# Row maxima of eleven units in each later batch split between ScalarE and VectorE

### Which function is being tuned?

```python
q, k, v = proj(Wq, bq), proj(Wk, bk), proj(Wv, bv)     # [B, L, 16, 8]
scores = einsum('bqhd,bkhd->bhqk', q, k) / scale + bias
attn = softmax(scores, axis=-1)                        # 1,024 keys to a query
out = einsum('bhqk,bkhd->bqhd', attn, v)
```

### What does the change do?

In batches 1 to 3, in the units listed in SHARED_AT (half, k), the max unit that is taken there, 24 units ahead, is computed as in the lead. GpSimd negates the first 512 key columns of a slot twice in a batch; a third matmul adds them to the second bank, so that it holds b - a; ScalarE takes its positive part between the unit's two exponentials; VectorE adds it to the first bank and takes the row extreme in one pass over 512 columns. In the last batch the units of half 7 are left out, since no max unit is taken there.

```diff
+SHARED_AT = [(3, 0), (3, 1), (3, 15), (4, 0), (4, 1), (4, 2), (4, 3), (7, 0), (7, 1), (7, 2), (7, 3)]
+SHARED_IN_BATCH = len(SHARED_AT)
...
+def shared(b, h, k):
+
+    return b > 0 and (h, k) in SHARED_AT and (h < HALVES - 1 or b < B - 1)
...
+def shared_number(b, h, k):
+
+    return (b - 1) * SHARED_IN_BATCH + SHARED_AT.index((h, k))
...
+def max_number(b, h, k):
+
+    return (b * HALVES + h) * PAIRS + k + LEAD
...
+        part_excess = sb("part_excess", [128, 2, 512])
+        part_sum = sb("part_sum", [128, 2, 512], BF16)
...
-            def max_half(b, h, k, kh):
+            def max_half(b, h, k, kh, in_two):
...
-                                      k_stack[rows, slot, head // 2, kh * 512:(kh + 1) * 512], start=True, stop=True)
-                if kh == 1:
+                                      k_stack[rows, slot, head // 2, kh * 512:(kh + 1) * 512], start=True,
+                                      stop=(kh == 0 or not in_two))
+                if kh == 1 and not in_two:
                     mm.then_inc(max_ready, 1)
+
+            def max_difference(b, h, k):
+
+                slot, head, qt = h // 2, max_head(k), k // HPS
+                q0 = (h % 2) * HALF + qt * 128
+                rows = slice(head % 2 * TILE, head % 2 * TILE + BIAS_END)
+                nc.tensor.matmul(max_slot(k)[:, 1, :], q_stack[rows, slot, head // 2, q0:q0 + 128],
+                                 k_minus[rows, head // 2, :], start=False, stop=True).then_inc(max_ready, 1)
...
+                        in_two = more and shared(b, h, k)
+                        if in_two:
+                            pe.wait_ge(minus_made, 2 * (2 * (b - 1) + (2 if h == HALVES - 1 else 1)))
                         for n in range(2):
                             if more:
-                                max_half(mb, mh, mk, n)
+                                max_half(mb, mh, mk, n, in_two)
                             wait_bank((b, h, "exp", 2 * k + n))
                             exp_half(b, h, k, n)
+                        if in_two:
+                            max_difference(mb, mh, mk)
...
                             nc.scalar.activation(probs[:, k, n, :], ring(b, h, "exp", 2 * k + n), ACT.Exp)\
                                 .then_inc(probs_ready, 1)
+                            if n == 0 and shared(b, h, k):
+                                act.wait_ge(max_ready, max_number(b, h, k) - LEAD + 1)
+                                i = shared_number(b, h, k)
+                                if i >= 2:
+                                    act.wait_ge(max_taken, max_number(b, h, k) - 1)
+                                nc.scalar.activation(part_excess[:, i % 2, :], max_slot(k + LEAD)[:, 1, :], ACT.Relu)\
+                                    .then_inc(part_ready, 1)
...
+            def take_shared(b, h, k):
+
+                mh, mk = ahead(h, k)
+                i = shared_number(b, h, k)
+                dve.wait_ge(part_ready, i + 1)
+                if i >= 2:
+                    dve.wait_ge(max_taken, max_number(b, h, k) - 1)
+                column = max_head(mk) * (HALF // 128) + mk // HPS
+                nc.vector.tensor_tensor_reduce(out=part_sum[:, i % 2, :], in0=max_slot(mk)[:, 0, :], in1=part_excess[:, i % 2, :],
+                                               scale=-1.0, scalar=FLOAT_MAX, op0=ALU.add, op1=ALU.min,
+                                               accum_out=neg_max[:, mh % 2, column:column + 1]).then_inc(max_taken, 1)
...
-                        if mh < HALVES:
+                        if shared(b, h, k):
+                            take_shared(b, h, k)
+                        elif mh < HALVES:
                             take_pair(b, mh, mk)
...
+            def negate_keys(b, slot, done, shifts, made):
+
+                pool.wait_ge(shift_lo, shifts)
+                pool.wait_ge(stack_loaded[slot], (b + 1 if slot > 0 else b) * 16 * 4)
+                pool.wait_ge(max_ready, done)
+                for odd in range(2):
+                    rows = slice(odd * TILE, odd * TILE + BIAS_END)
+                    if odd == 1:
+                        pool.wait_ge(minus_made, made + 1)
+                    nc.gpsimd.tensor_scalar(k_minus[rows, :, :], k_stack[rows, slot, :, 0:512], -1.0, None, ALU.mult)\
+                        .then_inc(minus_made, 1)
+                pool.wait_ge(minus_made, made + 2)
...
+                    if h == 2 and not first:
+                        negate_keys(b, 2, max_number(b - 1, HALVES - 1, 3) - LEAD + 1 if b > 1 else 0, b * HALVES + 4, 4 * (b - 1))
+                    if h == 6 and not first and not last:
+                        negate_keys(nb, 0, max_number(b, 4, 3) - LEAD + 1, b * HALVES + 8, 4 * (b - 1) + 2)
```

More of the change, by code:

```diff
@@ L285, in layer @@
         max_ready, max_taken = sem("max_ready"), sem("max_taken")
+        minus_made, part_ready = sem("minus_made"), sem("part_ready")
         lead_ready, excess_ready = sem("lead_ready"), sem("excess_ready")
```

### What does the profiler show before the change?

The page is one execution under the profiler, slowest core; times in us unless marked ns, Lnnn a source line. Parts: engine busy times, 40 slices in busy tenths (PEclk is TensorE's granted clock), DMA queues, the critical chain, the costliest instruction groups (busy, mean ns, idle before and its releaser), DMA issues.

```text
span 740.8 us, 12441 instructions
## 1 busy us (share of the span) xinstructions
PE 675.1 (91%) x4501; PEld 166.2 (22%) x4501; DVE 658.5 (89%) x824; ACT 597.7 (81%) x1144; POOL 194.6 (26%) x350
## 2 busy tenths in 40 slices
PE   8989999999999999999899999999899998899831
PEld 4322212221122221222222221222211121122120
DVE  5288999999999999999999999999999999996387
ACT  4478888888888888888888888898888888889900
POOL 2400120311002415450142414450142113330513
PEclk9558999999999999999999999999999999999965
DMA  2740003332041103342061103342051100000401
GB/s 69 184 113 2 16 16 100 100 93 67 16 115 51 30 16 101 101 101 58 16 143 51 31 17 100 101 100 59 17 115 52 44 2 17 16 16 16 121 21 29
DMA packets 39512, 45.13 MB, mean 61 GB/s; under 512 B 7950, under 2 KB 22421, under 8 KB 39452
## 3 DMA queue, kind: packets, MB, share of 16 engines
q1 hardware_dynamic: 38444, 44.02, 22.3%
q10 hardware_dynamic: 1008, 0.33, 0.2%
HBM read 21.60 MB, written 22.74 MB: 60 GB/s over the span
## 4 chain that ended last, share of the span: by engine, by line
PE 47%; DVE 45%; issue 4%; DMA 2%; ACT 1%; POOL 1%; POOLq 0%; SPq 0%; DVEq 0%; ACTq 0%
DVE neg_max L996 37%; PE psum L545 18%; PE psum L598 16%; PE psum L582 4%; DVE stats L1042 1%; PE psum L615 1%; PE psum L634 1%; ACT probs L949 1%; DVE denom L1015 1%; PE psum L726 1%; PE psum L694 1%; PE psum L727 1%; PE psum L654 1%; DMA denom<-head_outputs 1%; DVE amax L1065 1%
## 5 line engine op out<-in xcount | busy, mean ns | idle before, releaser
L996 DVE TENSOR_REDUCE neg_max<-psum 128x1 f32<-128x1024 f32 x488 | 577.6, 1216 | 32.7 <-PE psum L545 27.9
L949 ACT ACTIVATE probs<-psum 128x512 f32<-128x512 f32 x1024 | 534.1, 607 | 78.4 <-PE psum L582 78.1
L582 PE MATMUL psum<-q_stack,k_stack 53*128 53x512 bf16 x1024 | 331.6, 386 | 2.2
L545 PE MATMUL psum<-k_stack,q_stack 51*128 51x512 bf16 x976 | 290.2, 384 | 30.7 <-DVE neg_max L996 16.7
L598 PE MATMUL psum<-probs,v_stage 128*32 128x512 f32 x2048 | 273.4, 606 | 1.0 <-ACT probs L949 0.8
L545 PEld LDWEIGHTS psum<-k_stack,q_stack 51*128 51x128 bf16 x976 | 56.1, 94 | 340.8 <-DVE neg_max L996 268.2
L1323 POOL TENSOR_TENSOR shift_parts<-neg_max,zeros 128x16 bf16<-128x16 f32 x32 | 7.1, 222 | 389.0 <-DVE neg_max L996 372.4
L582 PEld LDWEIGHTS psum<-q_stack,k_stack 53*128 53x128 bf16 x1024 | 71.6, 93 | 85.1 <-ACT probs L949 80.1
L598 PEld LDWEIGHTS psum<-probs,v_stage 128*32 128x32 f32 x2048 | 40.4, 108 | 70.9 <-issue 56.6
L1350 POOL TENSOR_TENSOR v_stage<-v_full,bias_all 128x32 f32<-128x32 f32 x128 | 27.3, 254 | 5.8 <-DVE k_parts L1206 5.8
L867 ACT ACTIVATE rest<-psum 128x1024 bf16<-128x1024 bf16 (+2 forms) x6 | 4.5, 742 | 25.2 <-PE psum L645 25.2
(11 more groups left out here) (133 smaller groups left out, 351.3 us busy)
## 6 DMA issues: line engine op xcount, KB each, us to landing
head_outputs<-heads_sb SPq DMA_DIRECT2D x32, 256.0 KB, 2.0
q_stack<-query_rows SPq DMA_DIRECT2D x30, 192.0 KB, 4.6
k_stack<-key_rows_scratch SPq DMA_DIRECT2D x30, 192.0 KB, 5.4
query_rows<-q_parts SPq DMA_DIRECT2D x18, 256.0 KB
key_rows_scratch<-k_parts SPq DMA_DIRECT2D x18, 256.0 KB
x_res<-in_x SPq DMA_DIRECT2D x4, 512.0 KB, 7.2
x_in<-in_x SPq DMA_DIRECT2D x3, 512.0 KB, 4.3
numer<-head_outputs SPq DMA_DIRECT2D x3, 512.0 KB, 4.7
```

Source lines behind the costliest of these rows:

```text
L545: mm = nc.tensor.matmul(max_slot(k)[:, kh, :], q_stack[rows, slot, head // 2, q0:q0 + 128], k_stack[rows, slot, head // 2, kh * 512:(kh + ...
L582: nc.tensor.matmul(ring(b, h, "exp", 2 * k + n), k_stack[rows, slot, head // 2, kt * 128:(kt + 1) * 128], q_stack[rows, slot, head // 2, q ...
L949: nc.scalar.activation(probs[:, k, n, :], ring(b, h, "exp", 2 * k + n), ACT.Exp)\
L996: nc.vector.tensor_reduce(neg_max[:, h % 2, column:column + 1], max_slot(k), op=ALU.max, axis=AX.XY, negate=True).then_inc(max_taken, 1)
```

### How fast was the old version?

| | |
|---|---|
| device time, median of 3 runs | 745.16 us (744.57 to 745.41) |
| profiled execution, its own time | 742.62 us |
| its span | 740.8 us |
| busy TensorE / VectorE / ScalarE / GpSimd | 675.1 / 658.5 / 597.7 / 194.6 us |
| the chain that ended last, by engine | TensorE 47%, VectorE 45% |
| the largest line of that chain | the maxima on VectorE (L996), 37% |

### Did it help?

The edit hardly moved the run time (+0.34%).

The changed kernel took 745.95 us (median of 22 runs, 745.00 to 748.69) beside 743.83 us (741.99 to 746.46) for the kernel before, run with it: a ratio of 1.0034, with an interval of 1.0023 to 1.0045. The change makes the kernel slower by about a third of a per cent. The medians are 2.1 us apart, the lowest times 3.0 us.

The account below looks back on a forecast made before the run. VectorE sets the main loop's pace, ScalarE that of shared units; gains of 0.9 and 0.3 us less a 0.4 us loss make 0.8 us a batch, some 2 us in all: 743.0 us, 8 in 10 between 737.5 and 747.5.

Parts of the forecast that it names:

- a shared unit has three ScalarE passes, and taken by itself gains nothing: Main loop, 29 units: the Relu makes three ScalarE passes, 1.6 us, against 1.5 or 1.2 us before; ScalarE becomes the limit.
- the step from there to a gain: Halves 3 and 7: three score banks and two max slots smooth, ScalarE catches up; gains 0.9 and 0.3 us a batch.
- the loss in half 4: Around half 4: five shared units in succession, three with only 1.2 us before, lose 0.4 us a batch.
- the third matmul and the negations are hidden: Shared units: the added third matmul and the key negations on GpSimd were taken to be hidden.
- The other side that was named: Smoothing fails; about seven cheap half 4 units lose 0.4 us each; with Relu waits about 748 us; slower by over 0.2%: 0.28.

### Why was the prediction wrong?

**The main cause.** The Relu, which ScalarE has to make and VectorE has to wait for. With the Relu left out, and the third matmul and the key negations kept, the kernel took 735.57 us instead of 745.95. It costs in two ways.

The first is the wait: the 29 short passes took 12.5 us off VectorE's busy time and put 15.2 us of idle time in front of them. The Relu stands between a unit's two exponentials, so VectorE began no sooner than 1.12 us after the unit's first exponential had begun. At the first units of halves 3 and 7 VectorE takes up a unit 0.2 us after that exponential in the kernel before (274.94 and 275.14 us, 358.66 and 358.86 in batch 1); there the pass came 0.95 us late and saved 0.5. The second is ScalarE's load in half 4: a Relu that nobody reads, put into the kernel before at the same 29 units, lengthened half 4 by the same 0.60 us as the change and cost nothing in halves 3 and 7.

Of the 3.2 us that batches 1 to 3 took longer, half 4 has 1.8 (three times 0.60), half 3 1.0 (three times 0.34) and half 7 0.5 (twice 0.25), which is the whole within rounding.

**Right: a shared unit has three ScalarE passes, and taken by itself gains nothing.** A shared unit is one that is split between the two engines. Priced at 1.6 us, the interval measured 1.46 us (short passes at 278.50 and 279.96), against 1.5 us before where two statistics stand beside the reduction, and 1.2 us beside a small operation. So within a run of shared units little is won by the first kind (0.05 us) and 0.25 us lost by the second. The price was high because four exponentials shown together as 2.12 us were divided by four; from one start to the next it is 0.48 us.

**Wrong: the step from there to a gain.** The prediction let the three score banks and the two max slots smooth the rest out and put a gain of 0.9 us on half 3 and 0.3 on half 7 of each batch, because ScalarE can catch up behind the shared units; its sum had no term for VectorE's wait. ScalarE does catch up, but the time was lost on VectorE and was not won back there. At the first unit of half 3 of batch 1, (3, 0), VectorE lost 0.38 us (276.29 - 272.75 = 3.54 us from the reduction of (2, 14) to the statistics behind (3, 0) before, 279.11 - 275.19 = 3.92 after); the second shared unit won 0.04 back, and the remaining 0.34 was still there at the reduction of (3, 14): 294.32 - 272.75 = 21.57 us before and 297.10 - 275.19 = 21.91 after. Half 7 lost 0.25 us: from the reduction of (6, 14) to that behind the last moments, 367.89 - 356.47 = 11.42 us before and 371.51 - 359.84 = 11.67 after. With the first unit of each run left out, 8 of the 29, the kernel took 743.01 us, a ratio of 0.9998, and half 3 gained 0.15 us and half 7 0.2: there was something to smooth out, but a fraction of what was forecast.

**Right in sign, and too small: the loss in half 4.** Forecast 0.4 us a batch, measured 0.60 (14.38 us against 13.78 from unit (3, 14) to (4, 8)). In the kernel with the unread Relu ScalarE had no gap through five Relus and the copy of the head sums, a score matmul waited 0.37 us for its bank, and the maxima behind it were late. This way over TensorE was not in the prediction.

**Right: the third matmul and the negations are hidden.** In the changed kernel ScalarE is never idle before a Relu (0.0 us for all 29), so none is held up by the third matmul. For GpSimd's negations, 27.7 us of work, only GpSimd's own later additions waited, 2.7 us in all. The kernel that keeps both without the Relu is 1.1% faster than the one before; there, with no Relu to wait for, a pass did wait for the third matmul, 0.36 us at the first unit of half 7 of batch 1.

**The other side that was named** (the smoothing fails, every shared unit lasts three ScalarE passes, and with the waits for the Relu it makes about 748 us) came near what happened; the chance of a slower kernel had been put at 0.28. Its terms were not all met: a cheap unit of half 4 lost 0.25 us and not 0.4, and the late score matmul was missing.

**The number.** The forecast of 743.0 us started from 745.16 us, the median of three runs; in 22 runs the kernel before took 743.83. So 745.95 us lies inside the stated range, and even so the change is a loss of 0.34% where a gain of 0.3% was forecast. That the range holds it says nothing for the mechanism.

The Trainium skill, in "Perfetto Trace Analysis", section "Optimization Strategy", says that a kernel can have regimes between which the most-contended engine changes, and to look at the gaps on the limiting engine within the regime of interest and at what blocks there. The trace agrees: ScalarE's 82% for the whole said nothing of half 4, where in batch 1 of the changed kernel it had no gap from 296.89 to 307.78 us.

### What carries over to other kernels?

Before a part of the limiting engine's work is handed to another engine and taken back, read at each place how long the unit lies ready before the limiting engine takes it (its lead). The wait is what the hand-over takes less that lead, and it has to stay below what the hand-over saves. Here the hand-over takes 1.12 us from the unit's first exponential and the short pass saves 0.52 us, so a unit that stands alone should gain from a lead of about 0.6 us on; that bound is an estimate from these two numbers. Three leads measured in the kernel before agree with it: at 0.2 us a unit lost 0.38, at 0.77 us one that stood alone gained 0.15, at 1.34 us another gained 0.52.

The same operations at five units a batch with leads of 1.3 to 1.4 us, none of them next to another, made the kernel 740.57 us, a ratio of 0.9953, where at eleven units in three runs it was 1.0034. And an engine that is 82% busy over the whole has no room in a run of such units: space them out so that it can drain between them.

### What did the runs show of the hardware?

Passes of 512 fp32 columns from PSUM follow each other on ScalarE every 0.48 us, Relu and exponential mixed (starts at 277.38, 277.87 and 278.35 us in the changed kernel), while one instruction is shown as 0.60 us. In a long full stretch the shown duration grows to 0.78 us with the interval unchanged (starts at 301.33, 301.81 and 302.29 us in the kernel with the unread Relu), so a duration there is not the time that a pass costs; why it grows no run shows. No table was loaded for the mixture. The Trainium skill, in "ScalarE: Activation LUTs", section "Table sets: the hidden batching unit", says that cheap functions such as relu stand in every table set; the trace agrees, with one table load in the whole execution after, at its start.

GpSimd's negation of 51 x 1024 bf16 elements took 2.77 us, where its clipping of 128 x 1024 fp32 elements, also a tensor_scalar, took 1.04 us in the same execution. It was free here because nothing needed it soon.
